# Attention items of a gated cross-attention layer: self attention head by head, a new order on every engine, cross values with heads and tails stacked

## The chip, the cores and the metric

One core of one Trainium2 chip runs the whole program as one launch. The metric is the device time in microseconds (us); lower is better. Three runs of the kernel before gave a median of 614.52 us.

## What is computed

A block with gates: layer norm of x (4 batches of 256 tokens, width 256), then self attention of 16 query heads over 8 key/value groups (head width 128), cross attention of 16 further query heads against 64 context tokens per batch, a projection of both, a gated residual, and a mixture-of-experts feed-forward part. Cut to what matters here:

```
q  = LN(fp8(ln_out) @ wq)      k = LN(fp8(ln_out) @ wk)     v = fp8(ln_out) @ wv
qx = LN(fp8(ln_out) @ wqx)     kx, vx = cond @ w_kv_x
core = softmax(q k^T / sqrt(128)) v          # per batch and group: 2 heads x 256 x 256
xout = softmax(qx kx^T / sqrt(128)) vx       # per batch and group: 2 heads x 256 x 64
x   += gate * (fp8(cat(core, xout)) @ wproj)
```

## The kernel before, in words

A prologue loads and splits the weights into a 16-bit head and a 16-bit tail (so that products of heads and tails stand in for float32 products), and quantises the normalised tokens into xq. Then come 32 **items**, one for each batch and group; an item is two query heads, one key head and one value head of one batch. An epilogue does routing and the experts.

The items are software-pipelined by hand. Every engine has a function `item` (TensorE L466, ScalarE L755, VectorE L1074, GpSimd in the last block) that lists its steps in program order; an engine executes this list in order and waits on semaphores where it needs another. Within item i, TensorE does

- the self-attention scores of item i (attention_scores, L393: 12 products of 256 columns, into banks 3 and 4, one bank per head), the cross values of item i-1 (L448: three products of 512 columns over 64 partitions, heads by heads, heads by tails, tails by heads, by the helper `split3` on L276), the cross scores of item i (L403)
- the projections of item i+2 in two pieces (L353), around the transposes of the normalised queries of item i+1 (L380), then the transposes of its cross queries (L385), all through bank 7
- the output projection of item i-1 (out_project, L414: 16 products of 256 columns), the transposes of the probabilities of item i (L425, 8 of 128 columns), the transpose of the key (L389, 2), of the cross probabilities (L433, 4), and the values of item i (L439, two float32 products of 512 columns).

The other engines' steps and what hands over to what:

- VectorE: maxima of the scores (L1030), cross_out (L1061), cross maxima (L1034), round_out (three operations, L1067 to L1072), the reciprocal of the row sums (inverse, L1038), query_heads (a cast, L1020), sums (L999, the sum of squares of item i+2), cross_inverse (L1043), add_eps (L1003), accumulate (L1054, after out_project), query_heads of the cross queries, key heads and tails (L1024, L1026), cross_tail (L1047), normalise (L1008 and L1011, item i+2). `normalise` waits for the power of GpSimd, `accumulate` for the output projection.
- ScalarE: four exponentials with row sums (L717), the three affine copies of item i+1 (L711), squares of item i+2 (L693, L694), four cross exponentials (L725), two copies of the transposed probabilities (L733), the cross one (L738), copy_v (L700), quantise_in (L746, after the values).
- GpSimd: normalise_probs (L1305 and three times L1307), query_tails of the queries (L1296), normalise_cross_probs (L1313), power (L1290, the inverse square root for item i+2), copy_v (L1299), query_tails of the cross queries (L1296).

TensorE may transpose the cross probabilities only when `pxn_done` is up (L482), that is, when L1313 has ended. `attention_scores` waits for the key tails (klo_done), for the query tails and for the copies of the earlier probabilities.

Items 0 and 1 are written out, and between them stand leftovers of the prologue (proj_split on ScalarE, proj_tail on VectorE, L1129). Items 30 and 31 are written out too: they project nothing, and in their place ScalarE and VectorE split the first expert weights (weight_heads, weight_tails) and begin the layer norm of the epilogue (L1092, L1095). SyncE issues the loads; the context values reach their place by eight DMAs (L243, L244) that stand in its queue ahead of the last two loads of attention weights and of the loads of wproj (L236).

## Time and profile before

| what | before |
|---|---|
| device time, median of 3 runs | 614.52 us (614.34 to 615.97) |
| span of the profiled execution | 613.6 us |
| TensorE busy | 545.0 us, 89% |
| VectorE busy | 459.7 us, 75% |
| ScalarE busy | 385.1 us, 63% |
| GpSimd busy | 246.8 us, 40% |
| mean granted TensorE clock | 0.977 of full speed |

The profile gives the span from the first to the last instruction of one profiled execution; its own device time is not printed beside it. The median of the runs is 0.9 us above the span, which is what lies around it. Busy time counts matmuls with modelled ends; TensorE and GpSimd figures are the roughest.

### The profile page before, as it was taken

Reading aid. Unit: us, or ns where it says so; the run is one execution under the profiler, and the core shown is the slowest. Engines: PE = TensorE matmul, PEld = TensorE weight load, DVE = VectorE, ACT = ScalarE, POOL = GpSimd, SP = SyncE. Lnnn points to the kernel's source line nnn. Section 1 sums busy time; section 2 is a strip of 40 time slices with the busy share of each in tenths; the row PEclk is TensorE's granted clock in tenths of the full one; section 3 lists DMA queues with packets and bytes.
Section 4 is the critical chain, followed back from the end, with each engine's and each line's share of the span. In section 5 each row is a group of like instructions: output and inputs, shape, how many; then the busy total and the mean of one; then the engine's idle time right before and its main releaser. Section 6 shows DMA issues by size and latency. Waiting matters only on the chain.

```text
span 613.6 us, 14108 instructions
## 1 busy us (share of the span) xinstructions
PE 545.0 (89%) x4324; PEld 394.2 (64%) x4340; DVE 459.7 (75%) x892; ACT 385.1 (63%) x1009; POOL 246.8 (40%) x300
## 2 busy tenths in 40 slices
PE   3977567899999999999999999999986999999996
PEld 3857454676776777677677767767754455555554
DVE  5958977778877877887887888778798777665443
ACT  2538856776787677677767767776775554432221
POOL 1111144665566466656646665665654000000000
PEclk9989968999999999999999999999988999999999
DMA  7636531000000000000000000000002141001001
GB/s 250 195 104 191 184 95 53 21 2 0 0 0 0 0 0 0 0 0 0 0 0 0 0 0 0 0 0 0 0 3 71 32 115 40 1 2 34 0 0 36
DMA packets 9735, 21.91 MB, mean 36 GB/s; under 512 B 1921, under 2 KB 4449, under 8 KB 9714
## 3 DMA queue, kind: packets, MB, share of 16 engines
q1 hardware_dynamic: 9714, 21.64, 11.6%
q8 instruction: 12, 0.20, 0.1%
q14 instruction: 9, 0.07, 0.0%
HBM read 19.54 MB, written 1.05 MB: 34 GB/s over the span
## 4 chain that ended last, share of the span: by engine, by line
issue 31%; POOL 27%; PE 27%; DVE 9%; ACT 3%; DMA 1%; POOLq 1%; SPq 0%; DVEq 0%; ACTq 0%
PE ps L276 25%; POOL qklo L1296 10%; POOL rstd L1290 7%; POOL late L1307 7%; POOL vuse L1299 2%; POOL late L1313 1%; DVE wlo L923 1%; DMA ring<-in_wall 1%; PE ps L377 1%; DVE bn L876 1%; DVE plo L1132 1%; ACT q L620 1%; DVE var L999 0%; DVE xn L912 0%; DVE negmax L1030 0%
## 5 line engine op out<-in xcount | busy, mean ns | idle before, releaser
L276 PE MATMUL ps<-whi,xq 128*128 (+2 forms) x512 | 92.4, 248 | 2.8 <-DVE xq L940 1.6
L717 ACT ACTIVATE late<-ps,negmax 128x256 f32<-128x256 f32 x128 | 58.9, 472 | 55.1 <-DVE negmax L1030 55.1
L276 PE MATMUL ps<-wlo,xq 128*128 (+2 forms) x512 | 89.1, 248 | 0.0
L377 PE MATMUL ps<-cst,xn 128*128 128x128 f32 x320 | 53.8, 285 | 32.8 <-POOL late L1313 23.3
L620 ACT ACTIVATE q<-ps,aff 128x512 f32<-128x512 f32 (+2 forms) x98 | 71.5, 730 | 12.5 <-PE ps L377 6.3
L1305 POOL TENSOR_TENSOR late<-late,rinv 128x256 f32<-128x256 f32 x32 | 19.7, 616 | 139.4 <-DVE rinv L1038 139.4
L1296 POOL TENSOR_TENSOR qklo<-q,late 128x512 bf16<-128x512 f32 x64 | 74.0, 1156 | 4.0 <-DVE late L1020 4.0
L1290 POOL TENSOR_TENSOR rstd<-var,mhalf 128x10 f32<-128x10 f32 x32 | 64.1, 2004 | 23.3 <-DVE var L1003 23.3
L999 DVE TENSOR_REDUCE var<-sq 128x10 f32<-128x1280 f32 x32 | 47.5, 1485 | 34.0 <-ACT sq L694 34.0
L276 PE MATMUL ps<-xq,whi 128*128 128x512 f16 (+1 forms) x210 | 64.7, 385 | 0.9 <-DVE late L1230 0.7
L276 PE MATMUL ps<-phi,catq 128*128 (+1 forms) x256 | 60.2, 280 | 2.5 <-DVE catq L1072 2.5
L276 PE MATMUL ps<-late,vuse 128*128 128x512 f32 x128 | 61.6, 604 | 0.0
L377 PEld LDWEIGHTS ps<-cst,xn 128*128 128x128 f32 x320 | 34.4, 144 | 41.1 <-ACT q L620 27.7
L276 PE MATMUL ps<-plo,catq 128*128 (+1 forms) x256 | 60.0, 279 | 0.0
L276 PEld LDWEIGHTS ps<-whi,xq 128*128 (+1 forms) x512 | 50.5, 99 | 6.5 <-DVE xq L940 2.1
L276 PEld LDWEIGHTS ps<-wlo,xq 128*128 (+1 forms) x512 | 50.4, 99 | 3.4
L620 ACT ACTIVATE late<-late 128x512 f16<-128x512 f32 x28 | 17.6, 630 | 54.0 <-PE ps L276 47.1
L1307 POOL TENSOR_SCALAR late<-late,rinv 128x256 f32<-128x256 f32 x96 | 49.7, 532 | 0.0
L620 ACT ACTIVATE late<-ps,sm 128x256 bf16<-128x256 f32 x64 | 26.8, 470 | 32.6 <-PE ps L276 32.6
L620 ACT ACTIVATE late<-ps 128x512 f32<-128x512 f32 (+1 forms) x72 | 40.6, 632 | 9.6 <-PE ps L276 6.5
L276 PE MATMUL ps<-xq,wlo 128*128 128x512 f16 x112 | 43.0, 384 | 0.9 <-issue 0.2
L276 PE MATMUL ps<-cst,ring 128*128 128x128 f32 x256 | 33.0, 290 | 11.6 <-DMA ring<-in_wall 9.9
(162 smaller groups left out, 1394.5 us busy)
## 6 DMA issues: line engine op xcount, KB each, us to landing
ring<-in_wall SPq DMA_DIRECT2D x16, 512.0 KB, 4.5
ring<-in_ffn SPq DMA_DIRECT2D x13, 384.0 KB, 3.2
ring<-in_wp SPq DMA_DIRECT2D x8, 512.0 KB, 3.7
x_sb<-in_x SPq DMA_DIRECT2D x1, 1024.0 KB, 5.8
out<-x_sb SPq DMA_DIRECT2D x2, 512.0 KB, 3.1
vxhi<-phi SPq DMA_DIRECT2D x4, 128.0 KB, 2.3
vxlo<-plo SPq DMA_DIRECT2D x4, 128.0 KB, 2.3
ring<-in_t SPq DMA_DIRECT2D x3, 96.0 KB, 2.3
```

Of the source, the lines that this page charges most:

```text
L276: return nc.tensor.matmul(o, lhsT, rhs, start=start, stop=stop, **k)
L377: last = nc.tensor.transpose(bank(bk, P, h * S + t * P), xn[:, par, blk * D:(blk + 1) * D], ident)
L620: return nc.scalar.activation(o, i, ACT.Identity, **k)
L717: last = nc.scalar.activation(prob[:, n * S:(n + 1) * S], bank(3 + n // 2, S, (n % 2) * S), ACT.Exp, bias=negmax[:, n:n + 1], accum_out=rs ...
L876: V.bn_stats(bn[:, n, :], src[:, n * H:(n + 1) * H]).then_inc(s[bn_name], 1)
L923: last = V.scalar_tensor_tensor(o, src, wscale[:, 2 * k + c:2 * k + c + 1], hi, ALU.mult, ALU.subtract)
L999: V.tensor_reduce(var[:, :], flat_sq[:, :].rearrange("p (g d) -> p g d", d=D), AX, ALU.add).then_inc(s["red_done"], 1)
L1290: PL.tensor_tensor(rstd[:, :], var[:, :], mhalf[:, :], ALU.pow).then_inc(s["pow_done"], 1)
L1296: PL.tensor_tensor(qklo[:, cols], q32[:, cols], qk[:, cols], ALU.subtract).then_inc(s["qlo_done"], 1)
L1299: PL.tensor_scalar(vuse[:, par, :, :], vraw[:, par, :, :], 1.0, 1.0, ALU.mult, ALU.mult).then_inc(s["vuse_done"], 1)
L1305: PL.tensor_tensor(prob[:, 0:S], prob[:, 0:S], rinv[:, 0:1].to_broadcast([P, S]), ALU.mult)
L1307: last = PL.tensor_scalar(prob[:, n * S:(n + 1) * S], prob[:, n * S:(n + 1) * S], rinv[:, n:n + 1], 1.0, ALU.mult, ALU.mult)
```

## The change

The self attention of an item is worked head by head: scores, maxima, exponentials, reciprocal, normalisation, transposes and copies of head 0 and of head 1 are separate steps, and bank 3 or 4 now holds one head all the way. Every engine's order within an item is new. The normalised cross probabilities are written twice side by side into a new tile probxx, so that one transpose yields them on partitions 0 to 63 and again on 64 to 127; the copy out makes heads of both halves, VectorE turns the upper half into tails, and with vxhi loaded twice, one product over 128 partitions replaces two over 64. GpSimd's copy of v becomes a tensor_tensor with a column of ones. The diff, cut to its core (common indentation of eight taken off):

```diff
-vxhi = sb("vxhi", [SC, B * G * D], F16)
+vxhi = sb("vxhi", [P, B * G * D], F16)
...
+unit = sb("unit", [P, 1], F32)
...
-pxThi = sb("pxThi", [SC, 2 * S], F16)
-pxTlo = sb("pxTlo", [SC, 2 * S], BF16)
+pxT = sb("pxT", [P, 2 * S], F16)
+probxx = sb("probxx", [P, 4, 2, SC], F32)
...
-                sp.dma_start(vxhi[:, b * G * D:(b + 1) * G * D], vshi[rows, b // 2, :]).then_inc(s["ld_vx"], 16)
+                for half in range(2):
+                    sp.dma_start(vxhi[SC * half:SC * half + SC, b * G * D:(b + 1) * G * D], vshi[rows, b // 2, :]).then_inc(s["ld_vx"], 16)
...
-    def attention_scores(i):
+    def attention_scores(i, h):
...
-        wait(pe, "pT_done", 2 * i)
-        for h in range(2):
-            for t in range(2):
-                a = h * S + t * P
-                last = split3(bank(3 + h, S, t * S), qk[:, a:a + P], qklo[:, a:a + P], qk[:, 4 * S:5 * S], qklo[:, 4 * S:5 * S], True, True)
+        wait(pe, "pT_done", 2 * i - 1 + h)
+        for t in range(2):
+            a = h * S + t * P
+            last = split3(bank(3 + h, S, t * S), qk[:, a:a + P], qklo[:, a:a + P], qk[:, 4 * S:5 * S], qklo[:, 4 * S:5 * S], True, True)
...
-    def prob_transposes(i):
-        wait(pe, "pn_done", i + 1)
+    def prob_transposes(i, h):
+        wait(pe, "pn_done", 2 * i + h + 1)
...
-            for h in range(2):
-                for t in range(2):
-                    last = nc.tensor.transpose(bank(3 + tc, P, h * S + t * P), prob[:, (2 * h + t) * S + tc * P:(2 * h + t) * S + (tc + 1) * P], ident)
-            last.then_inc(s["pT_ps"], 1)
-    def cross_prob_transposes():
+            for t in range(2):
+                last = nc.tensor.transpose(bank(3 + h, P, tc * S + t * P), prob[:, (2 * h + t) * S + tc * P:(2 * h + t) * S + (tc + 1) * P], ident)
+        last.then_inc(s["pT_ps"], 1)
+    def cross_prob_transposes(i):
+        wait(pe, "pxn_done", i + 1)
...
-                last = nc.tensor.transpose(bank(5, P, h * S + t * P, SC), probx[:, (2 * h + t) * SC:(2 * h + t + 1) * SC], ident)
+                last = nc.tensor.transpose(bank(5, P, h * S + t * P), probxx[:, 2 * h + t, :, :].rearrange("p r t -> p (r t)"), ident)
...
     def values(i, par):
...
-        for tc in range(2):
-            wait(pe, "pT_done", 2 * i + tc + 1)
-            last = mm(bank(6), vuse[:, par, tc, :], pT[:, tc * 512:(tc + 1) * 512], tc == 0, tc == 1)
+        for h in range(2):
+            wait(pe, "pT_done", 2 * i + h + 1)
+            for tc in range(2):
+                last = mm(bank(6, S, h * S), vuse[:, par, tc, :], pT[:, h * 512 + tc * S:h * 512 + (tc + 1) * S], tc == 0, tc == 1)
...
     def cross_values(i):
...
-        last = split3(bank(7), vxhi[:, vc], vxlo[:, vc], pxThi[:, :], pxTlo[:, :], True, True)
-        last.then_inc(s["Ox_ps"], 1)
+        mm(bank(7), vxhi[:, vc], pxT[:, :], True, False)
+        mm(bank(7), vxlo[:, vc], pxT[0:SC, :], False, True).then_inc(s["Ox_ps"], 1)
...
     def item(i, par, first=False, project_next=True, transpose_next=True):
-        attention_scores(i)
+        attention_scores(i, 0)
         if not first:
             cross_values(i - 1)
         cross_scores(i)
         if project_next:
-            project(i + 2, (0, 2))
+            project(i + 2, (0, 2, 1, 3))
+        attention_scores(i, 1)
         if transpose_next:
             transpose_q(i + 1, 1 - par)
-        if project_next:
-            project(i + 2, (1, 3))
+        prob_transposes(i, 0)
+        cross_prob_transposes(i)
         if transpose_next:
             transpose_qx(i + 1, 1 - par)
         if not first:
             out_project(i - 1)
-        prob_transposes(i)
-        wait(pe, "pxn_done", i + 1)
         if transpose_next:
             transpose_key(i + 1, 1 - par)
-        cross_prob_transposes()
+        prob_transposes(i, 1)
         if not transpose_next:
             input_transposes(0, (0, 1))
         values(i, par)
...
-    def softmax(i):
-        wait(act, "max_done", i + 1)
-        wait(act, "pT_ps", 2 * i)
-        for n in range(4):
-            last = nc.scalar.activation(prob[:, n * S:(n + 1) * S], bank(3 + n // 2, S, (n % 2) * S), ACT.Exp,
+    def softmax(i, h):
+        wait(act, "max_done", 2 * i + h + 1)
+        wait(act, "pT_ps", 2 * i - 1 + h)
+        for n in (2 * h, 2 * h + 1):
+            last = nc.scalar.activation(prob[:, n * S:(n + 1) * S], bank(3 + h, S, (n % 2) * S), ACT.Exp,
...
     def cross_softmax(i):
...
-        wait(act, "pxT_ps", i)
+        wait(act, "pxn_done", i)
...
-    def prob_out(i):
+    def prob_out(i, h):
...
-        for tc in range(2):
-            wait(act, "pT_ps", 2 * i + tc + 1)
-            copy(pT[:, tc * 512:(tc + 1) * 512], bank(3 + tc)).then_inc(s["pT_done"], 1)
+        wait(act, "pT_ps", 2 * i + h + 1)
+        copy(pT[:, h * 512:(h + 1) * 512], bank(3 + h)).then_inc(s["pT_done"], 1)
     def cross_prob_out(i):
...
-        copy(pxThi[:, :], bank(5, 512, 0, SC)).then_inc(s["pxThi_done"], 1)
+        copy(pxT[:, :], bank(5)).then_inc(s["pxThi_done"], 1)
...
     def item(i, par, project_next=True, transpose_next=True):
-        softmax(i)
-        if transpose_next:
-            affine(i + 1, (0,))
+        softmax(i, 0)
+        cross_softmax(i)
         if project_next:
             squares(i + 2)
         else:
             for j in moe_early(i):
                 act.wait_ge(s["qkv_ps"], ITEMS)
                 weight_heads(j)
-        cross_softmax(i)
+        if transpose_next:
+            affine(i + 1, (0,))
+        softmax(i, 1)
+        if project_next:
+            copy_v(i + 2, par)
+        prob_out(i, 0)
         if transpose_next:
             affine(i + 1, (1,))
-        prob_out(i)
+        cross_prob_out(i)
         if transpose_next:
             affine(i + 1, (2,))
-        cross_prob_out(i)
+        prob_out(i, 1)
         if not transpose_next:
             input_heads(0, (0, 1))
-        if project_next:
-            copy_v(i + 2, par)
         quantise_in(i)
...
+    V.memset(unit[:, :], 1.0)
...
     def query_heads(i, n):
...
-        wait(dve, ("scores", "xscores")[n], i)
+        wait(dve, ("scores", "xscores")[n], (2 - n) * i)
...
-    def key_heads_and_tails(i):
+    def key_heads(i):
...
+    def key_tails(i):
...
-    def maxima(i):
-        wait(dve, "scores", i + 1)
-        V.tensor_reduce(negmax[:, 0:4], ps[:, 3:5, :].rearrange("p a (t s) -> p (a t) s", t=2), AX, ALU.max, negate=True).then_inc(s["max_done"], 1)
+    def maxima(i, h):
+        wait(dve, "scores", 2 * i + h + 1)
+        V.tensor_reduce(negmax[:, 2 * h:2 * h + 2], bank(3 + h).rearrange("p (t s) -> p t s", t=2), AX, ALU.max, negate=True).then_inc(s["max_done"], 1)
...
-    def inverse(i):
-        wait(dve, "exp_done", i + 1)
-        V.reciprocal(rinv[:, 0:4], rsum[:, 0:4]).then_inc(s["rinv_done"], 1)
+    def inverse(i, h):
+        wait(dve, "exp_done", 2 * i + h + 1)
+        V.reciprocal(rinv[:, 2 * h:2 * h + 2], rsum[:, 2 * h:2 * h + 2]).then_inc(s["rinv_done"], 1)
...
     def cross_tail(i):
...
-        V.tensor_tensor(pxTlo[:, :], bank(5, 512, 0, SC), pxThi[:, :], ALU.subtract).then_inc(s["pxTlo_done"], 1)
+        V.tensor_tensor(pxT[SC:P, :], ps[SC:P, 5, :], pxT[SC:P, :], ALU.subtract).then_inc(s["pxTlo_done"], 1)
...
     def item(i, par, first=False, project_next=True, transpose_next=True):
-        maxima(i)
+        maxima(i, 0)
         if not first:
             cross_out(i - 1)
         cross_maxima(i)
...
             round_out(i - 1)
         else:
             proj_tail(4)
-        inverse(i)
+        inverse(i, 0)
+        cross_inverse(i)
+        maxima(i, 1)
         if transpose_next:
             query_heads(i + 1, 0)
+        inverse(i, 1)
         if project_next:
             sums(i + 2)
-        if not project_next:
+            add_eps(i + 2)
+        else:
             if transpose_next:
                 dve.wait_ge(s["acc_done"], (B - 1) * G)
...
                 moe_input(0, MID)
             for j in moe_early(i):
                 weight_tails(j)
-        cross_inverse(i)
-        if project_next:
-            add_eps(i + 2)
         if not first:
             accumulate(i - 1)
         else:
             proj_tail(5)
+        cross_tail(i)
         if transpose_next:
+            key_heads(i + 1)
             query_heads(i + 1, 1)
-            key_heads_and_tails(i + 1)
-        cross_tail(i)
+            key_tails(i + 1)
         if project_next:
             normalise(i + 2, par)
...
-    key_heads_and_tails(0)
+    key_heads(0)
+    key_tails(0)
...
     def copy_v(i, par):
-        PL.tensor_scalar(vuse[:, par, :, :], vraw[:, par, :, :], 1.0, 1.0, ALU.mult, ALU.mult).then_inc(s["vuse_done"], 1)
-    def normalise_probs(i):
-        wait(pool, "rinv_done", 2 * i + 1)
-        PL.tensor_tensor(prob[:, 0:S], prob[:, 0:S], rinv[:, 0:1].to_broadcast([P, S]), ALU.mult)
-        for n in range(1, 4):
-            last = PL.tensor_scalar(prob[:, n * S:(n + 1) * S], prob[:, n * S:(n + 1) * S], rinv[:, n:n + 1], 1.0, ALU.mult, ALU.mult)
-        last.then_inc(s["pn_done"], 1)
+        PL.tensor_tensor(vuse[:, par, :, :], vraw[:, par, :, :], unit[:, 0:1].unsqueeze(2).to_broadcast([P, 2, D]), ALU.mult).then_inc(s["vuse_done"], 1)
+    def normalise_probs(i, h):
+        wait(pool, "rinv_done", 3 * i + 1 + 2 * h)
+        cols = slice(2 * h * S, (2 * h + 1) * S)
+        PL.tensor_tensor(prob[:, cols], prob[:, cols], rinv[:, 2 * h:2 * h + 1].to_broadcast([P, S]), ALU.mult)
+        cols = slice((2 * h + 1) * S, (2 * h + 2) * S)
+        PL.tensor_scalar(prob[:, cols], prob[:, cols], rinv[:, 2 * h + 1:2 * h + 2], 1.0, ALU.mult, ALU.mult).then_inc(s["pn_done"], 1)
     def normalise_cross_probs(i):
-        wait(pool, "rinv_done", 2 * i + 2)
-        px = probx.rearrange("p (n t) -> p n t", n=4)
-        PL.tensor_tensor(px, px, rinv[:, 4:8].unsqueeze(2).to_broadcast([P, 4, SC]), ALU.mult).then_inc(s["pxn_done"], 1)
+        wait(pool, "rinv_done", 3 * i + 2)
+        wait(pool, "pxT_ps", i)
+        px = probx.rearrange("p (n t) -> p n t", n=4).unsqueeze(2).to_broadcast([P, 4, 2, SC])
+        PL.tensor_tensor(probxx[:, :, :, :], px, rinv[:, 4:8].unsqueeze(2).unsqueeze(3).to_broadcast([P, 4, 2, SC]), ALU.mult).then_inc(s["pxn_done"], 1)
     def item(i, par, project_next=True, transpose_next=True):
-        normalise_probs(i)
+        normalise_probs(i, 0)
+        normalise_cross_probs(i)
         if transpose_next:
             wait(pool, "vraw_done", i + 2)
             wait(pool, "O_ps", i)
+            copy_v(i + 1, 1 - par)
             query_tails(i + 1, 0)
-        normalise_cross_probs(i)
+        normalise_probs(i, 1)
         if project_next:
             power(i + 2)
         if transpose_next:
-            copy_v(i + 1, 1 - par)
             query_tails(i + 1, 1)
```

## Rows read from the trace of the kernel before

**Rows 1.** Stretches (items 2-29, 0-1, 30-31): length, busy PE, PEld, DVE, ACT, POOL, clock, DMA

```profile
116.96:451.12 334.16, 313.71 (x2810) 243.06 (x2808) 266.49 (x505) 249.51 (x756) 204.78 (x252) 1.00 0.00 1
86.79:116.96 30.17, 25.46 (x204) 18.64 (x202) 21.50 (x36) 19.84 (x56) 15.94 (x18) 0.89 0.18 55
451.12:478.85 27.73, 20.09 (x131) 13.02 (x131) 22.83 (x51) 16.80 (x52) 10.99 (x16) 0.88 0.20 54
```

**Rows 2.** Timeline of one item, the ring that repeats: start us, us, engine, line

```profile
303.08 0.61 POOL L1313 TENSOR_TENSOR late<-late,rinv 128x256 f32<-128x256 f32 x1 [0.42 <-DVE rinv L1043]
...
303.82 0.43 PE L377 MATMUL ps<-cst,xn 128*128 128x128 f32 x2 [0.70 <-POOL late L1313]
...
304.53 1.88 PE L276 MATMUL ps<-late,vuse 128*128 128x512 f32 x4
...
306.25 0.27 PE L276 MATMUL ps<-late 128*128 128x256 f16 x1
...
312.05 1.02 ACT L693 ACTIVATE sq<-ps 128x1024 f32<-128x1024 f32 x1 [0.34 <-PE ps L276]
...
315.03 0.61 POOL L1313 TENSOR_TENSOR late<-late,rinv 128x256 f32<-128x256 f32 x1 [0.42 <-DVE rinv L1043]
```

**Rows 3.** Timeline of VectorE in the same stretch

```profile
305.22 0.43 DVE L1026 TENSOR_TENSOR qklo<-q,late 128x256 bf16<-128x256 f32 x1
...
305.56 0.68 DVE L1047 TENSOR_TENSOR pxTlo<-ps,pxThi 64x512 bf16<-64x512 f32 x1
...
306.17 1.21 DVE L1008 TENSOR_TENSOR xn<-ps,rstd 128x1024 f32<-128x1024 f32 x1
...
307.30 0.41 DVE L1011 TENSOR_TENSOR xn<-ps,rstd 128x256 f32<-128x256 f32 x1
...
307.76 1.23 DVE L1030 TENSOR_REDUCE negmax<-ps 128x4 f32<-128x1024 f32 x1
...
308.90 0.68 DVE L1061 TENSOR_TENSOR late<-ps,sm 128x512 bf16<-128x512 f32 x1
...
309.50 0.41 DVE L1034 TENSOR_REDUCE negmax<-ps 128x4 f32<-128x256 f32 x1
...
309.83 0.42 DVE L1067 TENSOR_SCALAR late<-late 128x1024 f16<-128x1024 bf16 x1
...
311.08 0.17 DVE L1038 RECIPROCAL rinv<-rsum 128x4 f32<-128x4 f32 x1
...
315.15 0.75 DVE L1054 SCALAR_TENSOR_TENSOR x_sb<-ps,pscale,x_sb 128x512 f32 x1
...
315.82 0.42 DVE L1020 CAST late<-q 128x512 f16<-128x512 f32 x1
```

**Rows 4.** Timeline of GpSimd (POOL) in the same stretch

```profile
305.60 0.40 POOL L1299 TENSOR_SCALAR vuse<-vraw 128x256 f32<-128x256 f32 x1
...
311.34 0.61 POOL L1305 TENSOR_TENSOR late<-late,rinv 128x256 f32<-128x256 f32 x1 [4.21 <-DVE rinv L1038]
...
311.93 1.55 POOL L1307 TENSOR_SCALAR late<-late,rinv 128x256 f32<-128x256 f32 x3
...
315.60 1.96 POOL L1290 TENSOR_TENSOR rstd<-var,mhalf 128x10 f32<-128x10 f32 x1
```

**Rows 5.** Timeline of TensorE: four cross-query transposes, 16 output products, first probability transpose

```profile
299.90 0.60 PE L377 MATMUL ps<-cst,xn 128*128 128x128 f32 x4
...
302.09 1.04 PE L430 MATMUL ps<-cst,late 128*128 128x128 f32 x8
```

**Rows 6.** Timeline near item 0: a cast of VectorE beside query_tails of GpSimd

```profile
81.78 1.15 POOL L1296 TENSOR_TENSOR qklo<-q,late 128x512 bf16<-128x512 f32 x1 [3.96 <-DVE late L1020]
82.06 1.16 DVE L1020 CAST late<-q 128x512 f16<-128x512 f32 x1 [0.42 <-ACT q L620]
```

**Rows 7.** Timeline of SyncE's queue in the prologue

```profile
55.53 0.60 SPq L244 DMA_DIRECT2D vxlo<-plo  x1
56.17 1.07 SPq L236 DMA_DIRECT2D ring<-in_wall  x2
```

More of the change, by code:

```diff
@@ L499, in _ @@
             transpose_heads(0, 8, 1, 1, 4)
-            pe.wait_ge(s["ld_vx"], 16 * 2 * B)
+            pe.wait_ge(s["ld_vx"], 16 * 3 * B)
             pe.wait_ge(s["vraw_done"], 1)
@@ L792, in proj_split @@
                 copy(phi[:, n * SLOT:(n + 1) * SLOT], ring[:, n % RING, :]).then_inc(s["raw_used_hi"], 1)
-            act.wait_ge(s["ld_vx"], 16 * 2 * B)
+            act.wait_ge(s["ld_vx"], 16 * 3 * B)
             proj_split(0)
@@ L1132, in proj_tail @@
                 V.tensor_tensor(plo[:, cols], ring[:, n % RING, :], phi[:, cols], ALU.subtract).then_inc(s["raw_used_lo"], 1)
-            dve.wait_ge(s["ld_vx"], 16 * 2 * B)
+            dve.wait_ge(s["ld_vx"], 16 * 3 * B)
             dve.wait_ge(s["lnT_ps"], 4)
```

## The prediction

> **What bounds the kernel now.** I read the busy table first: TensorE is busy 89% of the span, so it looks like the bound. I then cut the span at the starts of the maxima (L1030). Between item 2 and the maxima of item 30 lie 334.16 us for 28 items [rows 1], 11.93 us each: more than half of the time is one repeating item. In an item TensorE is busy 313.71 / 28 = 11.20 us, GpSimd 7.3, VectorE 9.5 and ScalarE 8.9 [rows 1]. None is full, so I looked for a ring of waits in the timeline of one item. The reader should follow it in [rows 2]: the normalisation of the cross probabilities starts at 303.08, the key transposes, which had idled 0.70 us for it, at 303.82 (0.74), the values at 304.53 (0.71), the scores of the next item at 306.25 (1.72), the squares, behind scores, cross work and both pieces of the projection, at 312.05 (5.80), and through squares, sums and reciprocal the next normalisation at 315.03 (2.98). The sum is 11.95. So today a period is TensorE's list from key transposes to projection plus 3.7 us in which it waits or does work off the ring. The reciprocal of the cross sums stands behind `sums` in VectorE's list, and `sums` waits for the squares: that is what makes the ring.
>
> **What the change takes out of this ring.** cross_softmax and cross_inverse move ahead of squares and sums. The cross reciprocal then needs only cross scores and maxima, early in the item. The old ring is gone, whatever else happens. TensorE's own list also gets shorter: one cross product of 512 columns at 0.21 us (a product of 256 takes a 0.11 us step: 16 of them and four transposes fill the 2.19 us from 299.90 to 302.09 [rows 5]). The list is today about 11.93 - 0.70 idle and some short hand-overs, 10.8 us; it becomes 10.6. If nothing took the place of the old ring, 28 x 1.3 = 36 us would go.
>
> **What is late next.** I laid the new lists of the four engines side by side with the steps of the rows, zero at the start of the first head's maxima. VectorE works through its list in order: maxima of one head (512 elements; the 1,024 took 1.14 to the next start, the 512 of cross_out 0.60: I take 0.60), cross_out 0.60, cross maxima 0.33, round_out 1.25, all of it start to start in [rows 3]: 2.78. The reciprocal reaches GpSimd 0.26 later (311.08 to 311.34 [rows 3, 4]): 3.04. Note that head 0's exponentials are ready about a us before; round_out stands in the way. GpSimd normalises head 0: one tensor_tensor, 0.59 to the next start, and one tensor_scalar, a third of 1.55 less a little overlap, 0.51 [rows 4]: 4.14. Then, still ahead of everything else, the cross probabilities, now 512 elements where there were 256. No row has this exact form. Bounds: 0.61 (the 256-element one [rows 2]) and 1.2 (twice that); nearest is the 512-element tensor_tensor of the query tails, 1.15 [rows 6]; I take 1.16: 5.30. TensorE follows 0.13 later (303.08 + 0.61 to 303.82 [rows 2]): 5.43. It does four cross transposes (six transposes took 0.71 [rows 2], so 0.48), then transpose_qx and out_project, together 2.19 [rows 5]: 8.10. VectorE's accumulate, queued behind the wait for it, starts 0.20 later (last product 0.16 beyond its step, plus a hand-over): 8.30. Accumulate 0.67, cross_tail 0.61 [rows 3], key cast 0.21 (half the elements of the next), query cast 0.34 (duration 0.42 less the usual 0.08 of overlap), key tails 0.34, normalise 1.13 + 0.34 [rows 3]: 11.94. Then VectorE is free for the next first maxima. This is a new ring: **11.94 us against 11.93 now**. I expect the steady part to change by about nothing, 28 x 0.01.
>
> **What lies beside this ring.** The second head's scores, maxima (0.60), exponentials and transposes, the extra reciprocal, affine copies, squares and sums: VectorE idles some 2 us of 11.94 and ScalarE 3, and these fall into the gaps. TensorE's values wait for accumulate (bank 6): 8.30 + 0.75 + 0.1 = 9.15, plus 1.72 [rows 2] gives 10.87; the next head-0 scores take 0.65 and 0.20 to arrive: 11.72, 0.22 before VectorE asks. Values are now four float32 products of 256 columns, as many columns with twice the weight loads; float32 transposes, each with its own load, step at 0.11 us, so a load hides beneath a product: 0, at most 0.4. GpSimd's chain: 5.30, copy_v as a tensor_tensor of 256 elements 0.61 instead of 0.40 [rows 2, 4], query tails 1.15, head 1's normalisation 1.10, power 1.96 [rows 4, 6]: 10.12, needed by normalise at 10.47. Slack 0.35, the thinnest that I can name. ScalarE's copy_v only moves up. The cast of VectorE that meets a GpSimd operation can be held by it: at 82.06 one took 1.16 instead of 0.42, until query_tails, begun at 81.78, was done [rows 6, 3]. In the new order query_heads falls onto the cross normalisation, so GpSimd's next step starts perhaps 0.3 late, and the slack is 0.05.
>
> Here a rule of the Trainium skill (page "SBUF — State Buffer", section "Who interferes with whom") speaks against the change: VectorE casts in a two-port mode, and operations with two SBUF inputs, are shut out by a running GpSimd operation for its whole length. By that rule the key casts and key tails, which now stand under power, would wait for its end; by the row they do not.
>
> The row: the cast at 315.82 took 0.42 under power, begun at 315.60 [rows 3, 4]. I charge nothing.
>
> **Prologue.** Four more DMAs stand in SyncE's queue at 0.64 us each (55.53 to 56.17 [rows 7]), ahead of the last two weight loads, which land 2.6 us later. ScalarE wanted the products of these weights some 2 to 3 us after they were ready, so I charge 0.5; bounds 0 and 2.6.
>
> **Items 0 and 1, 30 and 31.** They take 30.17 and 27.73 us, 6.3 and 3.9 more than two steady items [rows 1]. In item 0 the cross normalisation no longer waits behind squares and sums; about 1 us net, as proj_split still holds items 1 and 2. In item 30 it no longer waits behind the statistics and the splits of expert weights; but the values there still wait for accumulate, which stays behind both, so of the excess of 3.9 us I take 1 us off. In item 31 the values wait for accumulate either way: 0. Bounds for all of these: 5 us gained, 1 lost.
>
> **Sum.** Against the span of 613.6: 0 + 0.5 - 1 - 1 = -1.5, which gives 612.1; the median of the runs is 0.9 above the span, so **613.0**.
>
> **Rivals.**
> - *GpSimd becomes the ring (slower).* The place is power before normalise: it decides as soon as GpSimd's chain is more than 0.35 us later than worked out. For: the held cast above, and the unmeasured form of the cross normalisation. Against: head 0 and head 1 are each half of the old work. If it is 0.4 to 0.7 over, the period is 12.0 to 12.3, in the middle 28 x 0.22 = 6 us: **619**. Chance 0.24.
> - *The key casts are held by power (slower).* The key cast is due at 9.58, power ends at 10.12: 0.54 x 28 = 15: **628**. Row 315.82 speaks against it. Chance 0.06. This is the outcome by the rule of the Trainium skill named above.
> - *The doubled cross normalisation is cheap (faster).* At 0.61 the ring is 11.4; GpSimd's chain and the values would hold it near 11.5: 28 x 0.43 = 12: **601**. Chance 0.08.
> - *Steps and edges come out better (faster).* The period at 11.82 and 2 us more at the edges: 613 - 3 - 2 = **608**. Chance 0.16.
> - *The change does not do what it says:* head 1's scores stand behind the whole projection, so "head by head" shortens nothing for head 1. That is in my ring already and no case of its own.
>
> **How the numbers follow.** The forecast, 613.0, has 0.46; a tenth of a us in the ring is 2.8 us, so its own range is 610 to 616. A measurement of this kernel can tell some 0.3%, 1.84 us, from no change: faster means below 612.7, slower above 616.4. Of the 0.46, 0.20 falls below, 0.22 within, 0.04 above. With the rivals: faster 0.20 + 0.08 + 0.16 = 0.44; same 0.22 + 0.02 of the GpSimd rival = 0.24; slower 0.04 + 0.22 + 0.06 = 0.32. The range 605 to 621 leaves out the cheap normalisation (0.08), the held casts (0.06) and the worst of the GpSimd rival (0.04).
>
> **What would show it.** In the new profile: first maxima 11.9 us apart; L1313 at 1.16 us and no longer behind `sums`; TensorE idle about 0.7 us before the cross transposes, released by L1313; VectorE idle before accumulate, released by TensorE, and no idle between normalise and the next maxima. Wrong it would be if normalise waits for power, if maxima wait for TensorE, if L1313 is far from 1.16, or if the period is outside 11.8 to 12.1.

## Result, and the profile after

The changed kernel takes 634.55 us (median of 4 runs, 633.33 to 634.9), the kernel before 615.25 in the same comparison: ratio 1.031, 95% interval 1.0287 to 1.0332. The forecast was 613.0 with a range to 621. It is slower, and by far more than the range allowed.

Four windows of the changed kernel, cut where [rows 1] cut the kernel before, at the starts of the first maxima (columns: window, length, busy us of PE, PEld, DVE, ACT and POOL, granted clock, DMA share, GB/s):

```profile
116.15:471.96 355.81, 346.38 (x2891) 263.28 (x2891) 276.78 (x561) 252.32 (x756) 229.18 (x252) 1.00 0.00 1
86.94:116.15 29.21, 25.23 (x214) 19.70 (x211) 21.74 (x40) 19.73 (x56) 17.47 (x19) 0.93 0.19 58
471.96:485.87 13.91, 10.13 (x72) 8.01 (x71) 11.24 (x33) 8.73 (x26) 6.13 (x9) 0.88 0.11 29
485.87:631.50 145.63, 135.99 (x846) 77.00 (x845) 90.89 (x172) 57.29 (x103) 6.90 (x9) 0.98 0.11 32
```

Items 2 to 29 take 355.81 us instead of 334.16, 12.71 each instead of 11.93: 21.6 us lost. Items 0 and 1 gain 1.0 (29.21 against 30.17), the stretch before them loses 0.15, and all from the maxima of item 30 to the end takes 159.54 instead of 162.48, 2.9 less. Together that is the 17.9 us between the spans (631.5 and 613.6). Of the 2.9, item 30 gives 0.9; the other 2.0 lie behind the maxima of item 31 (147.71 before, 145.66 after) and are not put down to the change: in experiments 1 and 5, whose code there is that of the changed kernel, this stretch took 147.34 and 145.66. The clock in the steady part is full in both kernels, so it explains nothing. In the loop proper the maxima are 12.73 us apart, against 11.95.

The timeline of VectorE over one item of the changed kernel (start us, us, line):

```profile
302.57 0.75 DVE L1059 SCALAR_TENSOR_TENSOR x_sb<-ps,pscale,x_sb 128x512 f32 x1
303.35 0.69 DVE L1052 TENSOR_TENSOR pxT<-ps,pxT 64x512 f16<-64x512 f32 x1
304.07 0.29 DVE L1027 CAST late<-q 128x256 f16<-128x256 f32 x1
304.29 0.42 DVE L1023 CAST late<-q 128x512 f16<-128x512 f32 x1
304.62 0.42 DVE L1031 TENSOR_TENSOR qklo<-q,late 128x256 bf16<-128x256 f32 x1
305.07 1.23 DVE L1011 TENSOR_TENSOR xn<-ps,rstd 128x1024 f32<-128x1024 f32 x1
306.21 0.41 DVE L1014 TENSOR_TENSOR xn<-ps,rstd 128x256 f32<-128x256 f32 x1
306.54 0.68 DVE L1035 TENSOR_REDUCE negmax<-ps 128x2 f32<-128x512 f32 x1
...
309.33 0.16 DVE L1043 RECIPROCAL rinv<-rsum 128x2 f32<-128x2 f32 x1
...
312.58 0.43 DVE L1023 CAST late<-q 128x512 f16<-128x512 f32 x1 [0.74 <-ACT q L621]
313.40 0.17 DVE L1043 RECIPROCAL rinv<-rsum 128x2 f32<-128x2 f32 x1 [0.39 <-ACT late L718]
313.51 1.49 DVE L1002 TENSOR_REDUCE var<-sq 128x10 f32<-128x1280 f32 x1
315.03 0.27 DVE L1006 TENSOR_SCALAR var<-var 128x10 f32<-128x10 f32 x1
315.27 0.75 DVE L1059 SCALAR_TENSOR_TENSOR x_sb<-ps,pscale,x_sb 128x512 f32 x1
```

The maxima follow normalise without a gap, as forecast, and the reciprocal comes 2.79 us later, as forecast (2.78). But accumulate starts 8.73 after the maxima, not 8.30, and it does not wait for TensorE: add_eps, sums and the reciprocal of head 1 stand directly in front of it. And from accumulate to the next maxima it is 3.97 us, not 3.64: accumulate to cross_tail 0.78 (0.67 in [rows 3]), cross_tail to the key cast 0.72 (0.61), key tails to normalise 0.45 (0.34).

ScalarE and GpSimd in the same item:

```profile
310.49 1.02 ACT L694 ACTIVATE sq<-ps 128x1024 f32<-128x1024 f32 x1 [1.00 <-PE ps L278]
311.41 0.38 ACT L695 ACTIVATE sq<-ps 128x256 f32<-128x256 f32 x1
311.67 0.78 ACT L621 ACTIVATE q<-ps,aff 128x512 f32<-128x512 f32 x1
312.33 0.49 ACT L718 ACTIVATE late<-ps,negmax 128x256 f32<-128x256 f32 x1
```

```profile
302.68 2.07 POOL L1298 TENSOR_TENSOR rstd<-var,mhalf 128x10 f32<-128x10 f32 x1
...
310.60 1.04 POOL L1321 TENSOR_TENSOR probxx<-late,rinv 128x512 f32<-128x512 f32 x1
```

The doubled normalisation takes 1.04 us (I took 1.16), and power ends at 304.75, ahead of normalise. Neither binds. The cast at 304.07 takes 0.29 under power, so the rival of the held casts is out: the rule that the prediction set against its row does not show under power. ScalarE is the one that waits: 1.00 us for the projection. TensorE around it, one item later, with the end of normalise on VectorE:

```profile
318.58 0.38 PE L278 MATMUL ps<-pxT,vxhi 128*128 128x512 f16 x1
318.90 0.39 PE L278 MATMUL ps<-pxT,vxlo 64*128 64x512 f16 x1
318.92 0.42 DVE L1014 TENSOR_TENSOR xn<-ps,rstd 128x256 f32<-128x256 f32 x1
319.21 0.20 PE L278 MATMUL ps<-kxhi,late 128*128 x1
...
319.55 0.19 PE L278 MATMUL ps<-kxhi,qklo 128*128 x1
319.79 0.28 PE L278 MATMUL ps<-whi,xq 128*128 x1
...
323.03 0.27 PE L278 MATMUL ps<-late 128*128 128x256 f16 x1
```

The 32 projection products run from 319.79 to 323.03, 3.24 us. They wait for normalise (xn_done), which ended at 319.34, and begin 0.45 us after it (median 0.46). In the kernel before the two halves took 1.33 and 1.32, with the granted clock at 1.00 in both kernels:

```profile
308.76 0.27 PE L276 MATMUL ps<-whi,xq 128*128 x1
...
310.09 0.60 PE L377 MATMUL ps<-cst,xn 128*128 128x128 f32 x4
310.53 0.27 PE L276 MATMUL ps<-whi,xq 128*128 x1
...
311.85 0.60 PE L377 MATMUL ps<-cst,xn 128*128 128x128 f32 x4
```

So the ring that binds is another one than mine. From one normalise end (306.62) to the next (319.34): projection out at 310.49 for the squares 3.87; squares 1.18; affine copy 0.66; exponentials of head 1 and reciprocal 1.18 (312.33 to 313.51); sums and add_eps 1.76; accumulate to normalise's end 4.07. The sum is 12.72. I call it ring R.

### The profile page after: what moved, and what is told of

It is laid out like the page before. It is cut to its first block, busy times and chain, and to the rows that moved or that the text cites. A ratio compares the mean times of both kernels' runs of the same rounds, so it can differ in the third digit from the quotient of the medians.

```text
span 631.5 us, 14632 instructions
## 1 busy us (share of the span) xinstructions
PE 577.0 (91%) x4436; PEld 418.8 (66%) x4436; DVE 468.8 (74%) x957; ACT 387.8 (61%) x1009; POOL 274.1 (43%) x300
## 4 chain that ended last, share of the span: by engine, by line
POOL 29%; PE 28%; issue 26%; DVE 9%; ACT 4%; DMA 2%; POOLq 1%; DVEq 0%; ACTq 0%
PE ps L278 26%; POOL rstd L1298 9%; POOL qklo L1304 6%; POOL probxx L1321 4%; POOL late L1315 4%; POOL late L1313 3%; POOL vuse L1307 2%; DVE bn L878 1%; DMA x_sb<-in_x 1%; DVE xn L915 1%; DVE wlo L926 1%; DVE late L929 1%; POOLq L183 1%; ACT q L621 1%; DVE var L1002 1%
## 5 line engine op out<-in xcount | busy, mean ns | idle before, releaser
L278 PE MATMUL ps<-whi,xq 128*128 (+2 forms) x512 | 105.0, 253 | 1.9 <-DVE wlo L926 1.1
L278 PE MATMUL ps<-wlo,xq 128*128 (+2 forms) x512 | 102.5, 248 | 0.0
L1304 POOL TENSOR_TENSOR qklo<-q,late 128x512 bf16<-128x512 f32 x64 | 77.5, 1211 | 37.0 <-DVE late L1023 36.1
L1313 POOL TENSOR_TENSOR late<-late,rinv 128x256 f32<-128x256 f32 x64 | 39.4, 615 | 110.7 <-DVE rinv L1043 110.6
L1298 POOL TENSOR_TENSOR rstd<-var,mhalf 128x10 f32<-128x10 f32 x32 | 68.0, 2126 | 28.0 <-DVE var L1006 24.9
L1035 DVE TENSOR_REDUCE negmax<-ps 128x2 f32<-128x512 f32 x64 | 43.8, 685 | 42.7 <-PE ps L278 42.7
L278 PE MATMUL ps<-late,vuse 128*128 128x256 f32 x256 | 62.9, 388 | 5.4 <-issue 1.5
L278 PE MATMUL ps<-xq,whi 128*128 128x512 f16 x224 | 66.6, 379 | 0.9 <-DVE late L1238 0.7
L278 PEld LDWEIGHTS ps<-late,vuse 128*128 128x128 f32 x256 | 45.9, 189 | 16.9 <-issue 11.8
L694 ACT ACTIVATE sq<-ps 128x1024 f32<-128x1024 f32 x32 | 32.8, 1026 | 30.3 <-PE ps L278 28.9
```

The lines of the kernel that those rows point to most:

```text
L278: return nc.tensor.matmul(o, lhsT, rhs, start=start, stop=stop, **k)
L694: nc.scalar.activation(flat_sq[:, 0:8 * D], ps[:, base:base + 2, :].rearrange("p a b -> p (a b)"), ACT.Square, scale=D ** -0.5)
L1035: V.tensor_reduce(negmax[:, 2 * h:2 * h + 2], bank(3 + h).rearrange("p (t s) -> p t s", t=2), AX, ALU.max, negate=True).then_inc(s["max_do ...
L1298: PL.tensor_tensor(rstd[:, :], var[:, :], mhalf[:, :], ALU.pow).then_inc(s["pow_done"], 1)
L1304: PL.tensor_tensor(qklo[:, cols], q32[:, cols], qk[:, cols], ALU.subtract).then_inc(s["qlo_done"], 1)
L1313: PL.tensor_tensor(prob[:, cols], prob[:, cols], rinv[:, 2 * h:2 * h + 1].to_broadcast([P, S]), ALU.mult)
```

## Experiments

Every kernel was timed against the kernel before (614 to 616 us). "Period" is the distance of the first maxima of two items in the loop. The expectations call the runs by labels: x1 to x7 are experiments 1 to 7, x9 to x13 are experiments 8 to 12. R is ring R; L is the theory, from the first expectation on, that TensorE hands out the projection's products late, one by one, after the wait has ended.

**1. Scores of head 1 ahead of the projection.**

```diff
-                if project_next:
-                    project(i + 2, (0, 2, 1, 3))
-                attention_scores(i, 1)
+                attention_scores(i, 1)
+                if project_next:
+                    project(i + 2, (0, 2, 1, 3))
```

> The changed kernel with the scores of head 1 moved ahead of the projection on TensorE; nothing else. Theory R, the ring read from the profile after: normalise -> projection (it waits for xn_done) -> squares -> affine -> exponentials of head 1 -> inverse -> sums -> add_eps -> accumulate -> cross_tail -> normalise. In it the 32 projection products take 3.24 us where they took 1.33 + 1.32 before. Sub-theory L (the sequencer has no lead when the wait ends, so products are issued late one by one): with 0.65 us of scores in front the projection takes 2.65 to 2.75 us and ends as early as now or 0.1 earlier; period 12.6 to 12.7, time 631 to 635. Rival C (32 products with register addresses in a row are slow as such): they still take 3.24 us, the squares start 0.45 later, period 13.15, time about 646. By the ring on record in the prediction (P) nothing changes: 634.

Measured 638.31 us, ratio 1.036 (1.033 to 1.039), period 12.74. The projection fell to 2.78 us, so 32 products in a row are not slow as such. But it started 0.93 us after normalise instead of 0.46 and so ended where it had ended before, 3.70 after it. The median is 3.8 us above the changed kernel's, the profiled span 6.5: 2.6 of them lie ahead of item 2 (its maxima came at 118.71 instead of 116.15), 2.2 between items 2 and 30, most of it in the first turn (13.85 instead of 12.19), and 1.7 behind the maxima of item 31. Their cause stays open.

**2. Cross values unstacked in the changed kernel.** Two tiles of 64 partitions, three products and one normalisation of 256 elements, as before; the wait for pxn_done moved ahead of the transposes of head 0. There TensorE waits for it, 0.28 us an item (7.5 us in 27 items), but accumulate does not come to wait for TensorE, so this does not set the period.

```diff
-                mm(bank(7), vxhi[:, vc], pxT[:, :], True, False)
-                mm(bank(7), vxlo[:, vc], pxT[0:SC, :], False, True).then_inc(s["Ox_ps"], 1)
+                last = split3(bank(7), vxhi[:, vc], vxlo[:, vc], pxThi[:, :], pxTlo[:, :], True, True)
+                last.then_inc(s["Ox_ps"], 1)
```

> The changed kernel with cross values as before: three products, 64-partition tiles, cross probabilities normalised once (256 elements). Theory R: the normalisation of the cross probabilities is not on the ring, cross_tail is: it costs 0.72 us to the next start after the change and 0.61 before, and accumulate ahead of it 0.79 instead of 0.67; so 0.2 us an item come back, period 12.5, time 628. Ring on record (P): the cross normalisation comes back too (1.04 to 0.61), 0.63 us an item, time 617. If the stacked form were a gain on balance: slower than 635.

624.45 us, ratio 1.016 (1.013 to 1.018), period 12.35: 0.38 us an item come back. Both expectations missed: 0.2 by ring R, 0.63 by the ring of the prediction.

**3. The stack alone in the kernel before.** With the second copy of vxhi, and GpSimd's doubled normalisation.

```diff
-                last = split3(bank(7), vxhi[:, vc], vxlo[:, vc], pxThi[:, :], pxTlo[:, :], True, True)
-                last.then_inc(s["Ox_ps"], 1)
+                mm(bank(7), vxhi[:, vc], pxT[:, :], True, False)
+                mm(bank(7), vxlo[:, vc], pxT[0:SC, :], False, True).then_inc(s["Ox_ps"], 1)
...
-                V.tensor_tensor(pxTlo[:, :], bank(5, 512, 0, SC), pxThi[:, :], ALU.subtract).then_inc(s["pxTlo_done"], 1)
+                V.tensor_tensor(pxT[SC:P, :], ps[SC:P, 5, :], pxT[SC:P, :], ALU.subtract).then_inc(s["pxTlo_done"], 1)
```

> The kernel before with only the stacked cross values (doubled normalisation, doubled vxhi, two products). In the ring of before the cross normalisation grows by 0.43 us (1.04 instead of 0.61) and one 512-column product (0.21) goes: period 12.15, 28 x 0.22 = 6 us more, 621. Rival: the longer normalisation is hidden and the product saved counts alone: 609 to 612.

629.22 us, ratio 1.023 (1.020 to 1.026), period 12.34. Stacking alone costs 0.39 us an item, twice what I expected. In the ring of [rows 2] the step over the normalisation grew by 0.43 as expected (1.04 us long). The cross values got 0.22 shorter, but most of that was lost again on the same path: the first half of the projection took 1.48 instead of 1.33, so scores to squares went only from 5.80 to 5.77. Two VectorE steps grew here too (key tails to cross_tail 0.46, cross_tail to normalise 0.73); behind them VectorE waits 0.40 and 1.01 us for ScalarE, so they do not lie on the ring themselves. But normalise now ends nearer to the projection, which starts 0.59 us after it instead of 1.06.

**4. One rounding operation left out** (the middle one of round_out, so the output is not rounded).

```diff
-                V.tensor_scalar(hq, yq, NUDGE, TOP, ALU.mult, ALU.min).then_inc(s["round_done"], 1)
-                wait(dve, "round_done", 2 * i + 1)
-                V.tensor_scalar(hq.bitcast(U16), hq.bitcast(U16), MAGIC, MAGIC, ALU.add, ALU.subtract).then_inc(s["round_done"], 1)
+                V.tensor_scalar(hq, yq, NUDGE, TOP, ALU.mult, ALU.min).then_inc(s["round_done"], 2)
```

> The changed kernel without the middle one of the three operations of round_out on VectorE (the rounding by a large constant is left out; 0.46 us an item). It lies on the ring on record (P) between the maxima and GpSimd: by P the period drops by 0.46, 28 x 0.46 = 13 us, time 621. By R it lies beside the ring: period within 0.05 of 12.73, time 632 to 635.

634.72 us, period 12.72. My ring from maxima through round_out to GpSimd does not set the time.

**5. TensorE's offset registers ahead of the wait.**

```diff
-                if 0 in kinds and not fresh:
-                    wait(pe, "vraw_done", i)
-                    wait(pe, "xn_done", i)
                 tok = [held(pe, (i // G) * S + t * P) for t in range(2)]
                 gc = held(pe, (i % G) * GW)
+                if 0 in kinds and not fresh:
+                    wait(pe, "vraw_done", i)
+                    wait(pe, "xn_done", i)
```

> The changed kernel with TensorE's registers for the projection (token and weight offsets) worked out ahead of the wait for xn_done instead of behind it. Theory L (the sequencer starts on the projection only when normalise has ended, 0.24 us ahead of the array's need, and has no lead): the first product starts 0.1 to 0.25 us sooner after normalise (0.45 now), the projection still takes over 3 us, the period drops by 0.1 to 0.25, time 627 to 632. Rival: the slow projection is a matter of the array or of the weight loads: no change, 634 to 635.

634.43 us, 0.46 and 3.24 us as before. A miss: these few registers are not what costs the time.

**6. cross_tail on partitions 0 to 63.** The tails then take the lower half, and the product with the values' tails uses them where it should use the heads.

```diff
-                V.tensor_tensor(pxT[SC:P, :], ps[SC:P, 5, :], pxT[SC:P, :], ALU.subtract).then_inc(s["pxTlo_done"], 1)
+                V.tensor_tensor(pxT[0:SC, :], ps[0:SC, 5, :], pxT[0:SC, :], ALU.subtract).then_inc(s["pxTlo_done"], 1)
```

> The changed kernel with cross_tail computed on partitions 0 to 63 instead of 64 to 127 (so the cross values are not the reference's). It separates the place of this operation from the doubled normalisation. If an operation that starts in another quadrant waits for the one before it, and the next one too, accumulate to cross_tail goes back from 0.79 to 0.67 us and cross_tail to the key cast from 0.72 to 0.61: 0.23 us an item on ring R, period 12.50, time 628. Rival: the place costs nothing and x2's 10 us came from the shorter normalisation: 633 to 635.

623.51 us, ratio 1.012 (1.010 to 1.014), period 12.34: the place of one operation is worth 11 us. VectorE in this kernel:

```profile
261.55 0.75 DVE L1059 SCALAR_TENSOR_TENSOR x_sb<-ps,pscale,x_sb 128x512 f32 x1
262.22 0.67 DVE L1052 TENSOR_TENSOR pxT<-ps,pxT 64x512 f16<-64x512 f32 x1
262.82 0.28 DVE L1027 CAST late<-q 128x256 f16<-128x256 f32 x1
...
263.35 0.41 DVE L1031 TENSOR_TENSOR qklo<-q,late 128x256 bf16<-128x256 f32 x1
263.69 1.21 DVE L1011 TENSOR_TENSOR xn<-ps,rstd 128x1024 f32<-128x1024 f32 x1
...
265.15 0.67 DVE L1035 TENSOR_REDUCE negmax<-ps 128x2 f32<-128x512 f32 x1
```

The steps are 0.67, 0.60 and 0.34 again, from accumulate to the next maxima 3.60 instead of 3.97. The operations behave as if one that starts at another partition than the last waits for it to end, instead of overlapping by 0.1 us. That the third of them is normalise, two casts later, was not expected: it is the next that reads PSUM, at partition 0, after cross_tail read PSUM at 64. This is what the Trainium skill says (page "VectorE: DVE Perf Modes", section "Two Vector instructions with no wait between them"): an instruction is held until all earlier ones have finished when an input starts in another quadrant of 32 partitions than the last one read from the same memory. By that rule all three holds were to be foreseen; the rows agree, 0.11, 0.12 and 0.11 us.

**7. Sums over half the heads** (five of ten variances are left as they were, from item 2 on).

```diff
-                V.tensor_reduce(var[:, :], flat_sq[:, :].rearrange("p (g d) -> p g d", d=D), AX, ALU.add).then_inc(s["red_done"], 1)
+                k = LNB if not isinstance(i, int) or i > 1 else 2 * LNB
+                V.tensor_reduce(var[:, 0:k], flat_sq[:, 0:k * D].rearrange("p (g d) -> p g d", d=D), AX, ALU.add).then_inc(s["red_done"], 1)
```

> The changed kernel with the sums of squares over half of the heads from item 2 on (640 of 1280 elements, the other variances are left as they were). It takes 0.67 us off VectorE between inverse and accumulate. Ring R: the period falls until accumulate waits for out_project (0.3 us earlier than now) or normalise for power: 0.3 to 0.67 us an item, time 616 to 626. If sums were off the ring: 634.

632.66 us, period 12.57: 0.16 an item, about half of the least I had expected, and only 1.9 us in the median, as items 0 and 1 took 32.04 us here instead of 29.21 (open). accumulate now waits 0.27 us for out_project: a second ring, with the same projection, squares and affine copy and then transpose_qx and out_project, lies 0.16 us behind R.

**8. The kernel before with its cross softmax early** (ScalarE: cross_softmax ahead of squares; VectorE: cross_inverse ahead of sums, add_eps behind them; GpSimd: cross normalisation ahead of the query tails).

```diff
+                cross_softmax(i)
...
-                cross_softmax(i)
...
+                cross_inverse(i)
...
+                    add_eps(i + 2)
...
-                cross_inverse(i)
-                if project_next:
-                    add_eps(i + 2)
...
+                normalise_cross_probs(i)
...
-                normalise_cross_probs(i)
```

> The kernel before, whole and unstacked, with one idea of the change alone: cross_softmax ahead of squares, cross_inverse ahead of sums, add_eps right behind sums, the cross normalisation ahead of the query tails. It breaks the ring of before without moving the projection. By the rows of before the values then wait for accumulate, due at 316.2 instead of 316.48: period 11.65, time 607. Rival: squares and sums, 0.7 us later, take the gap back through power and normalise: 613 to 618.

617.94 us, ratio 1.0035 (1.002 to 1.005), period 12.23: a miss. Sums start 6.26 us after the maxima instead of 5.62, accumulate 8.03 instead of 7.39 [rows 3], and the values wait for it. The idea at the heart of the change does not pay here even alone.

**9. The stack turned over, values kept.** Tails low, heads high; vxlo loaded to partitions 64 to 127 above zeros.

```diff
-                        sp.dma_start(vxlo[:, b * G * D:(b + 1) * G * D], vslo[rows, b // 2, :]).then_inc(s["ld_vx"], 16)
+                        sp.dma_start(vxlo[SC:P, b * G * D:(b + 1) * G * D], vslo[rows, b // 2, :]).then_inc(s["ld_vx"], 16)
...
-                mm(bank(7), vxlo[:, vc], pxT[0:SC, :], False, True).then_inc(s["Ox_ps"], 1)
+                mm(bank(7), vxlo[:, vc], pxT[:, :], False, True).then_inc(s["Ox_ps"], 1)
...
+            PL.memset(vxlo[0:SC, :], 0.0).then_inc(s["ld_vx"], 16)
```

> The changed kernel with the stack turned over and the reference's values kept: tails on partitions 0 to 63, heads on 64 to 127, the tails of the values loaded to 64 to 127 above 64 rows of zeros, so that both products run over 128 partitions. cross_tail then starts in the same quadrant as its neighbours. Theory Q (three VectorE operations are held because their quadrant differs from the one before): as x6, period 12.34, time 622 to 625. If x6 was fast only because of what it left out: 630 to 635.

625.77 us, ratio 1.017 (1.015 to 1.020), period 12.34. The gain of experiment 6 stays with the full computation.

**10 to 12. TensorE's loop written out** in the changed kernel, in that of experiment 9 and in the kernel before.

```diff
-            with pe.Fori(1, ITEMS // 2 - 1) as j:
+            for j in range(1, ITEMS // 2 - 1):
```

> The changed kernel with TensorE's loop over items written out, so that no projection product has a register address. Theory L (the sequencer needs some 0.1 us for each product with register addresses and has too small a lead): the projection falls from 3.24 to 2.65 to 2.75 us, the period by 0.5 to 0.6, time 617 to 620. Rival: the array or the weight loads are the cause, or the projection is not on the ring: 631 to 635.

> x10 and x11 together. If L and Q are separate terms of one ring, both count: period 11.9, time 611 to 614; if another ring lies right behind (GpSimd's two normalisations, cross transposes, out_project, accumulate), 613 to 618.

> The kernel before with TensorE's loop written out. There the projection starts 1.06 us after normalise has ended and runs at 1.32 us a half with register addresses: by L nothing to gain, 613 to 617. If register addresses cost time on TensorE anyway, below 610.

The changed kernel: 621.36 us, ratio 1.010 (1.007 to 1.012), period 12.17, the projection 2.64 us although it starts only 0.24 after normalise. Both corrections: 610.69 us, ratio 0.992 (0.989 to 0.994), period 11.83, 0.8% faster than the kernel before. The kernel before written out: 612.13 us, ratio 0.995 (0.993 to 0.997), period 11.88, a little better than L allowed; its projection was at full speed already. Against this kernel, the fair rival, the new order with both corrections is ahead by 1.4 us, and the two intervals overlap: what the new order itself gains is not shown.

Medians of 18 items, us:

| kernel | projection starts after normalise | projection | sum | period |
|---|---|---|---|---|
| changed | 0.46 | 3.24 | 3.69 | 12.73 |
| 9, tails low | 0.45 | 3.24 | 3.69 | 12.34 |
| 6, tail at 0 | 0.62 | 3.07 | 3.69 | 12.34 |
| 2, unstacked | 0.84 | 2.86 | 3.70 | 12.35 |
| 1, scores first | 0.93 | 2.78 | 3.70 | 12.74 |
| 10, written out | 0.24 | 2.64 | 2.88 | 12.17 |
| 11, both | 0.40 | 2.64 | 3.04 | 11.83 |

The sum is constant as long as TensorE runs a loop with addresses from registers. It gets 32 such products out no sooner than 3.7 us after the wait has ended, 0.115 each with the start shared out, where the array needs 2.64; written out, the projection takes the array's time. In the kernel before the projection starts 1.06 us after normalise and has four transposes between the halves, so it stays clear of this limit: its first sixteen products are out 2.38 us after normalise, against 2.10 in the changed kernel. Experiment 3 meets it there (0.59 + 1.48 = 2.07). The dependence on the wait and on the loop's form is shown. That the register addresses are what counts, and not the loop itself, was not separated, and that the instruction front end is the place is an inference from these numbers.

With the loop written out, the ring of the prediction does appear. In the kernel of experiment 10 TensorE waits for GpSimd's doubled normalisation, and VectorE before accumulate for TensorE:

```profile
301.52 0.68 DVE L1035 TENSOR_REDUCE negmax<-ps 128x2 f32<-128x512 f32 x1
...
304.30 0.16 DVE L1043 RECIPROCAL rinv<-rsum 128x2 f32<-128x2 f32 x1
...
305.57 1.04 POOL L1321 TENSOR_TENSOR probxx<-late,rinv 128x512 f32<-128x512 f32 x1
...
306.66 0.66 PE L437 MATMUL ps<-cst,probxx 128*128 128x128 f32 x4 [0.35 <-POOL probxx L1321]
...
309.71 0.75 DVE L1059 SCALAR_TENSOR_TENSOR x_sb<-ps,pscale,x_sb 128x512 f32 x1 [0.31 <-PE ps L278]
...
313.68 0.68 DVE L1035 TENSOR_REDUCE negmax<-ps 128x2 f32<-128x512 f32 x1
```

Its steps are maxima to reciprocal 2.78, to the doubled normalisation 1.27, to the cross transposes 1.09, to accumulate 3.05, to the next maxima 3.97: 12.16. In experiment 11 they are the same but for the last:

```profile
252.84 0.60 PE L430 MATMUL ps<-cst,late 128*128 128x128 f32 x4
253.78 0.66 PE L437 MATMUL ps<-cst,probxx 128*128 128x128 f32 x4 [0.34 <-POOL probxx L1322]
...
256.50 0.39 DVE L1006 TENSOR_SCALAR var<-var 128x10 f32<-128x10 f32 x1
256.83 0.75 DVE L1059 SCALAR_TENSOR_TENSOR x_sb<-ps,pscale,x_sb 128x512 f32 x1
...
260.44 0.68 DVE L1035 TENSOR_REDUCE negmax<-ps 128x2 f32<-128x512 f32 x1
```

The last step is 3.61 and the period 11.83, where the prediction had 11.94. The loss of 0.78 us an item thus splits into 0.56 by which the late projection makes ring R longer than the ring of the prediction and 0.34 of held VectorE steps that lie on both rings, less 0.12 by which the ring of the prediction, without them, is shorter than the 11.95 of the kernel before.

## Why the prediction was wrong

- *What bounds before, and that the old ring would go:* held as far as the after profile shows; the cross normalisation no longer stands behind sums.
- *The new ring of 11.94 us:* the step that failed. "These fall into the gaps" put squares, affine copies, exponentials of head 1 and sums beside the ring, and the projection ahead of them was given no length behind its wait for normalise. Together they were the ring, of 12.72 us, and the prediction never added it up. The projection took 3.24 us instead of the 2.65 of its two halves before, and ended 3.7 after normalise. Beside this, three terms of the predicted ring itself were mis-sized: the VectorE steps around cross_tail were taken from [rows 3] though the change moves it to partition 64, each too short, by 0.11, 0.12 and 0.11 us. Removing the late projection gives back 0.56 us an item, the holds 0.39, both together 0.90, against a loss of 0.78.
- *TensorE's saving:* the cross values did get 0.22 us shorter, but stacked alone they lose 0.39 an item.
- *GpSimd's new operation:* 1.04 measured, 1.16 taken. GpSimd's chain and the key casts under power: neither happened.
- *Maxima directly behind normalise, reciprocal at 2.8, TensorE released by L1321:* the first two held; the third only in the kernels of experiments 10 and 11, whose loop is written out.
- *Prologue and edges:* the stretch before item 0 lost 0.15 (0.5 was taken). Items 0 and 1 gained 1.0 (1 was taken); item 30 went from 14.8 to 13.91, 0.9 (1 was taken). In the other runs of the changed order with its loop, items 0 and 1 took 29.2 to 32.0, so the agreement there is in part luck.
- *The rivals:* none named a late projection. Both on the slower side had GpSimd as the cause, and ring R does not pass through GpSimd.

## What to carry to other kernels

When a wait moves next to a long run of instructions with register addresses, count how many of them the engine must issue after the wait: here, in a loop, 32 took 3.7 us, 0.115 each, where the array needed 2.64. Do not take an operation's step from a row in which it stood on other partitions: a move to the upper half cost 0.11 us at the operation itself and at two behind it. And when laying out a new order, list every ring through each wait with its slack, not only the one that replaces the old one: in experiment 11, with both surprises gone, add_eps starts 0.33 us ahead of accumulate where 0.24 is its step without a wait (315.03 to 315.27), so ring R was, by this estimate, only 0.1 us shorter than mine, and 0.66 us more at the projection (3.70 against 3.04) made it the longer one.

## What the hardware showed that was not expected

A 64-partition product behind a 128-partition one starts late: 318.58, 318.90, 319.21 are steps of 0.32 and 0.31 us for 512 columns, where products of one kind behind each other step by 0.22 (307.66, 307.88, 308.10 for the 64-partition ones of the kernel before). With both over 128 partitions (experiment 9) the projection follows 0.17 us earlier than in experiment 6. And VectorE's hold reaches across two casts that read only SBUF to the next instruction that reads PSUM.
